# A four-layer Mamba, MoE and linear-attention block, reworked from batches of 1,024 tokens to interleaved parts of 512

## The diff under test

The whole program is written anew. A part is half a batch, 512 tokens; there are eight. Time is cut into 229 steps, each written out (no hardware loops). In a step each part takes a step of its own stage, so that up to seven parts are in work at once; a new scan starts every 16 steps. A scan step is one state of one part: two units of 128 channels by 512 tokens.

- The decays go to PSUM; the scan reads one operand from there. A second part of a batch starts from the kept end state of the first.
- C is loaded replicated over the partitions beside B. The scan's output is multiplied by C on POOL, in every fourth unit on DVE, and PE sums the 16 products in PSUM with a product by the identity. `u * D` goes to the same sum.
- The convolution is four products with shifted input, with weights multiplied by the taps beforehand.
- Top-2 experts: the 1,024 (token, expert) pairs of a part are sorted by expert into 20 tiles of 80 rows, by indirect DMA into DRAM (8 a part); each tile runs with one expert's weights, loaded for the tile, in plain float32; biases come in by a product with a one-hot row; the outputs go to DRAM and are gathered back (8 indirect DMAs a part).
- Attention and the last layer's first half are the same work on 512 tokens. The eight top-1 experts at the end are unchanged.

```diff
-        self.eng, self.sem, self.per, self.base, self.count = eng, sem, per, batch * per, 0
+        self.eng, self.sem, self.count = eng, sem, 0
...
-    NT = T // P
-    HALF = 512
-    NB = T // HALF
+    H = 512
+    NT = H // P
+    PARTS = T // H
+    NB = BATCH * PARTS
...
+    TR = 80
+    NTL = (2 * H + E * (TR - 1)) // TR
+    NP = NTL // 2
+    SCAN0 = 15
+    D_F, D_E, D_C, D_G = 18, 29, 65, 87
+    PAIR_AT = [PAIR0 + p * 8 // 5 for p in range(NP)]
+    STEPS = scan_at(NB - 1) + D_G + LAST + 1
...
-        dA = big[:, 0:4, :]
+        yacc = ps[:, 0:2, :]
+        dA = ps[:, 2:4, :]
...
-                        for b in range(NB):
-                            last = nc.gpsimd.tensor_tensor(
-                                bx[:, 2 * nn + h, b * HALF:(b + 1) * HALF], dtu[:, h, b * HALF:(b + 1) * HALF],
-                                b_rep[:, slot, b * HALF:(b + 1) * HALF], ALU.mult)
+            def inputs_of_scan(b, n):
...
+                    G.tensor_tensor(bx[:, g % UR, :], dtu[:, b % 2, h, :], bc[:, m % BCR, 0, :], ALU.mult)\
+                        .then_inc(bx_ready, 1)
+            def outputs_of_scan(b, n):
...
+                for h in range(NH):
+                    if by_dve(n, h):
+                        continue
...
+                    G.tensor_tensor(hc[:, g % UR, :], hs[:, g % UR, :], bc[:, m % BCR, 1, :], ALU.mult)\
+                        .then_inc(hc_pool, 1)
...
+        def by_dve(n, h):
+            return n % 2 == 1 and h == 1
...
-                    for tt in range(2):
-                        t = 2 * q + tt
-                        last = V.scalar_tensor_tensor(
-                            out=acc[:, t, :], in0=pz[:, q % 2, tt * DI:(tt + 1) * DI],
-                            scalar=c_tok[:, t, bass.ds(e * 2 + nn, 1)], in1=acc[:, t, :],
-                            op0=ALU.mult, op1=ALU.add)
+            def add_outputs(b, n):
+                for h in range(NH):
...
+                        mm(yacc[:, h, :], d_diag[:, h, :], u[:, h, :], start=True, stop=False)
+                    wait_hc(pe, g + 1)
+                    mm(yacc[:, h, :], ident, hc[:, g % UR, :], start=False, stop=(n == N - 1)).then_inc(acc_done, 1)
...
-                    for n, (w, x_) in enumerate(((w1_lo, x1_hi), (w1_hi, x1_lo), (w1_hi, x1_hi))):
+                    for part, bank in ((1, gate_of(j)), (0, up_of(j))):
+                        for jj in range(NJ):
+                            at = part * I + jj * IC
+                            o_ = bank[:, jj * TR:(jj + 1) * TR]
+                            mm(o_, w1_s[:, j % W1R, at:at + IC], tokens, start=True, stop=False)
+                            last = mm(o_, bias_s[:, at:at + IC], which, start=False, stop=True)
...
+            for t in range(STEPS):
+                for b, k in parts_at(t, -1):
+                    if 0 <= k < N:
+                        inputs_of_scan(b, k)
+                for b, k in parts_at(t, D_E):
+                    experts(b, k)
+                for b, k in parts_at(t, D_C):
+                    attention(b, k)
+                for b, k in parts_at(t, 1):
+                    if 0 <= k < N:
+                        outputs_of_scan(b, k)
+                for b, k in parts_at(t, D_G):
+                    dispatch(b, k)
```

More of the change, by code:

```diff
@@ new lines, in build_program @@
+        xg = sb("xg", [TR, 2, TG, D])
+        xgT = sb("xgT", [P, 2, TG * TR])
+        yo = sb("yo", [TR, 2, OG, D])
+        got = sb("got", [P, 2, NT, D])
+        x2n = sb("x2n", [P, NT, D])
+        x2nT = sb("x2nT", [P, H])
+        att = sb("att", [P, 8, H])
+        exp_k, kx, exp_q, q, v, sk, kv, skv = [att[:, j, :] for j in range(8)]
+        qk, wide_den, num, o, diff, mix, gate, res_t = exp_k, exp_q, kv, q, sk, exp_k, kx, skv
+        wide_tok = wide_den.rearrange("p (t d) -> p t d", d=D)
@@ L138, in build_program @@
                                                         ("rstd", [])))
-        res_scale = sb("res_scale", [P, 2, NT])
[L140 to L146, removed]
+        lg, mx, ixf = ({n: sb(f"{what}_{n}", [P, NT, 8]) for n in ("ffn", "moe")}
+                       for what in ("logits", "sorted", "experts"))
+        ix = {n: sb(f"indices_{n}", [P, NT, 8], U32) for n in ("ffn", "moe")}
+        sm = sb("sm", [P, 4, NT])
+        tokw = sb("tokw", [P, 4, 2, NT])
+        pair = sb("pair", [P, 2, NT, E])
+        pair_rank = sb("pair_rank", [P, 2, NT, E])
+        both_b = sb("both_b", [P, NT, E], BF16)
+        tot_f = sb("tot_f", [P, E, NT + 1])
+        cum_f = sb("cum_f", [P, E, NT + 1])
+        rk_f = sb("rk_f", [P, NT, E])
+        over = sb("over", [P, E, MAXT])
+        ntile = sb("ntile", [P, 3, E])
+        below = sb("below", [P, NTL, E])
+        emap_f = sb("emap_f", [P, 2, NTL])
+        emap = sb("emap", [P, 2, NTL], U32)
+        sel = sb("sel", [BK, 2, NTL], BF16)
+        slot_f = sb("slot_f", [P, 2, NT])
+        slot = sb("slot", [P, 4, 2, NT], U32)
+        res_scale = sb("res_scale", [P, 2, NT])
+        d0 = sb("d0", [P, NT, ED])
+        d1 = sb("d1", [P, NT, ED])
         oh_b = sb("oh_b", [P, NT, ED], BF16)
@@ L203, in build_program @@
+        side_filled = [sem(f"side_filled{n}") for n in range(2)]
+        side_read = [sem(f"side_read{n}") for n in range(2)]
         var_ready = {n: sem(f"var_ready_{n}") for n in LN}
         rstd_ready = {n: sem(f"rstd_ready_{n}") for n in LN}
[L205 to L221, removed]
+        xn_ready = {n: sem(f"xn_ready_{n}") for n in LN if n != "moe_again"}
@@ L226, in build_program @@
         dtu_ready = sem("dtu_ready")
-        acc_zero = sem("acc_zero")
-        b_loaded = [sem(f"b_loaded{n}") for n in range(4)]
+        bc_loaded = [sem(f"bc_loaded{n}") for n in range(BCR)]
         exp_ready = sem("exp_ready")
@@ L231, in build_program @@
         scan_done = sem("scan_done")
[L232 to L239, removed]
+        carried = sem("carried")
+        hc_dve = sem("hc_by_dve")
+        hc_pool = sem("hc_by_pool")
+        acc_done = sem("acc_done")
@@ new lines, in build_program @@
+        y3_ready = sem("y3_ready")
+        gap_ready = sem("gap_ready")
+        gexp_ready = sem("gap_exp_ready")
+        both_ready = sem("both_ready")
+        weights_ready = sem("token_weights_ready")
+        slot_ready = sem("slot_ready")
+        emap_ready = sem("emap_ready")
+        sel_ready = sem("sel_ready")
+        xs_scattered = [sem(f"xs_scattered{n}") for n in range(2)]
+        xg_loaded = [sem(f"xg_loaded{n}") for n in range(2)]
+        w_loaded = [sem(f"w_loaded{n}") for n in range(W2R)]
@@ new lines, in build_program, with side_bank, fill, filled @@
+        side_no = {f: n for n, f in enumerate(f for t in range(STEPS) for f in side_fills(t))}
+        def side_bank(name, b):
+            return ps[:, 6 + side_no[name, b] % 2, :]
+        def fill(pe, name, b):
+            n = side_no[name, b]
+            if n >= 2:
+                pe.wait_ge(side_read[n % 2], n // 2)
+            return side_bank(name, b)
+        def filled(eng, name, b):
+            n = side_no[name, b]
+            eng.wait_ge(side_filled[n % 2], n // 2 + 1)
+            return side_bank(name, b)
@@ new lines, in dve_units, with wait_hc, batch_part, stored_groups @@
+        def dve_units(g):
+            return sum(by_dve(j // NH % N, j % NH) for j in range(g))
+        def wait_hc(eng, g):
+            eng.wait_ge(hc_dve, dve_units(g))
+            eng.wait_ge(hc_pool, g - dve_units(g))
+        def batch_part(b):
+            return x[b // PARTS, b % PARTS * H:(b % PARTS + 1) * H].rearrange("(t p) d -> p t d", p=P)
+        def stored_groups(b, g):
+            return (b * NTL // OG + g) // 2 * 16 + 16
+        def loaded_groups(b, g):
+            return (b * NTL // TG + g) // 2 * 16 + 16
@@ new lines, in _ @@
+            pool.wait_ge(wl[0], 5 * 16)
+            pool.wait_ge(wl[1], (7 + 2 * NJ) * 16)
+            pool.wait_ge(bias_split, 2)
+            for part in range(3):
+                rows_ = slice(32 * part, 32 * part + E)
+                if part:
+                    pool.wait_ge(bias_split, 3 * part + 2)
+                G.tensor_copy(bias_s[rows_, :], bias_f[rows_, :]).then_inc(bias_split, 1)
+                G.tensor_copy(bias_of[rows_, :], numbers[0:E, 0:1]).then_inc(bias_split, 1)
+                if part < 2:
+                    pool.wait_ge(bias_split, 3 * part + 4)
+                    G.tensor_tensor(bias_f[32 * part + 32:32 * part + 32 + E, :], bias_f[rows_, :], bias_s[rows_, :],
+                                    ALU.subtract).then_inc(bias_split, 1)
@@ new lines, in dispatch @@
+            def dispatch(b, k):
+                if k == 12:
+                    pool.wait_ge(idx_ready, b + 1)
+                    pool.wait_ge(resid_ready, b + 1)
+                    if b:
+                        pool.wait_ge(scattered, (b * NT + 1) * 16)
+                    for tt in range(NT):
+                        G.indirect_dma_start(
```

(169 more changed lines are left out.)

1721 lines of the change are left out of this document (770 added, 951 removed).

## The computation

```python
x = L0_attn_x                                   # (4, 1024, 128)
x = x + mamba(layernorm(x))                     # D_INNER 256, 16 states, conv of 4 taps
x = x + moe_top2(layernorm(x))                  # 8 experts, inner 336, softmax of the 2 best
x = x + decay_attention(layernorm(x))           # 16 heads, decaying sums of k and k*v over time
x = x + moe_top1(layernorm(x))                  # own layer norm, 8 experts, inner 512, 256 places each
# mamba, the scan:
def step(h, e):
    a_t, b_t, u_t, c_t = e
    h = a_t * h + b_t * u_t[..., None]          # h: (batch, 256, 16)
    y_t = jnp.einsum('bdn,bn->bd', h, c_t)      # the sum over the 16 states, weighted by C
    return (h, y_t)
y = jnp.swapaxes(yT, 0, 1) + u * D
return y * _silu(z) @ W_out
# moe_top2: every expert on every token, the weights of all but two are zero
for e in range(E):
    h = x @ W1[e] + b1[e]
    a, g = jnp.split(h, 2, axis=-1)
    act = a * jax.nn.silu(g)
    out = out + cw[:, e:e + 1] * (act @ W2[e] + b2[e])
```

## The kernel as it stood

| what | value |
| --- | --- |
| median of 3 runs | 1302.38 us (1299.9 to 1303.71) |
| the profiled execution, its time | 1305.36 us |
| its span | 1302.6 us |
| granted TensorE clock, mean | 0.82 of full |
| PE busy | 945.6 us (73%) |
| DVE busy | 1002.9 us (77%) |
| POOL busy | 729.5 us (56%) |
| ACT busy | 572.0 us (44%) |
| chain that ended last | PE 39%, DVE 31%, issue 13%, POOL 6% |

### One profiled run, no edit

One profiled execution on the slowest core, in us unless ns is written; L12 is line 12 of the kernel. 1 busy time (PEld: TensorE's weight loads), 2 busy tenths in 40 slices (PEclk: granted clock), 3 DMA queues, 4 the chain that ended last, 5 costly groups with the idle time before them and its releaser, 6 DMA issues.

```text
span 1302.6 us, 17070 instructions
## 1 busy us (share of the span) xinstructions
PE 945.6 (73%) x4876; PEld 717.8 (55%) x4876; DVE 1002.9 (77%) x2033; ACT 572.0 (44%) x670; POOL 729.5 (56%) x406
## 2 busy tenths in 40 slices
PE   2634445678989868888888586888887779995436
PEld 1223335346767753666776444677766457783326
DVE  3289998539999997699999994999999934447411
ACT  1532220366565614755655246565661342232332
POOL 3099992039998503599983031999882341111324
PEclk9655556769999977799999876899998679997569
DMA  3211110023131100231220003132213121100011
GB/s 127 66 55 59 62 51 1 0 83 93 54 96 54 42 1 3 81 97 52 93 85 12 1 0 99 49 97 64 80 40 110 37 68 38 32 16 0 23 52 53
DMA packets 49510, 69.18 MB, mean 53 GB/s; under 512 B 4893, under 2 KB 35086, under 8 KB 49328
## 3 DMA queue, kind: packets, MB, share of 16 engines
q1 hardware_dynamic: 47264, 64.44, 16.7%
q0 software_dynamic: 2192, 4.10, 0.9%
HBM read 62.07 MB, written 9.75 MB: 55 GB/s over the span
## 4 chain that ended last, share of the span: by engine, by line
PE 39%; DVE 31%; issue 13%; POOL 6%; ACT 3%; DVEq 2%; DMA 1%; ACTq 0%; POOLq 0%
PE pm L972 12%; DVE acc L1330 8%; PE pz L1003 7%; PE pw L987 7%; DVE big L1314 5%; POOL big L497 5%; DVE x L1358 2%; PE pw L799 2%; DVE act_s L1344 2%; PE pw L810 1%; PE pz L827 1%; ACT sg L744 1%; PE pm L799 1%; PE pm L946 1%; DVE chan L1131 1%
## 5 line engine op out<-in xcount | busy, mean ns | idle before, releaser
L497 POOL TENSOR_TENSOR big<-chan,b_rep 128x512 f32<-128x512 f32 x256 | 516.4, 2053 | 158.0 <-DVE chan L1144 88.7
L1314 DVE TENSOR_TENSOR_SCAN big<-big 128x1024 f32<-128x1024 f32 x128 | 332.9, 2601 | 16.5 <-POOL big L497 9.6
L1003 PE MATMUL pz<-consts_s,big 128*128 128x128 f32 x1024 | 183.2, 322 | 153.2 <-DVE big L1314 86.5
L1003 PEld LDWEIGHTS pz<-consts_s,big 128*128 128x128 f32 x1024 | 137.8, 163 | 202.8 <-DVE acc L1330 86.8
L1330 DVE SCALAR_TENSOR_TENSOR acc<-pz,c_tok,acc 128x256 f32<-128x256 f32 x512 | 213.7, 467 | 7.2 <-PE pz L1003 7.0
L744 ACT ACTIVATE sg<-pm,b_s 112x512 f32<-112x512 f32 x192 | 127.9, 687 | 196.0 <-PE pm L972 195.2
L972 PE MATMUL pm<-x_hi,w_lo 128*112 128x512 f32 x384 | 172.7, 450 | 31.9 <-DVE act_s L1344 17.9
L987 PE MATMUL pw<-w_s,act_s 112*128 112x128 f32 x1536 | 182.0, 275 | 2.0 <-DVE act_s L1344 2.0
L987 PEld LDWEIGHTS pw<-w_s,act_s 112*128 112x128 f32 x1536 | 179.2, 192 | 6.3 <-issue 2.6
L734 ACT ACTIVATE big<-chan,neg_a 128x1024 f32<-128x1024 f32 x128 | 141.6, 1143 | 93.4 <-DVE big L1314 91.7
L1344 DVE SCALAR_TENSOR_TENSOR act_s<-pm,b_s,sg 112x512 f32<-112x512 f32 x192 | 138.3, 739 | 50.6 <-ACT sg L744 50.6
(11 more groups left out here) (228 smaller groups left out, 1115.3 us busy)
## 6 DMA issues: line engine op xcount, KB each, us to landing
b_rep<-bT_scratch SPq DMA_DIRECT2D x64, 512.0 KB, 5.5
w_s<-in_w SPq DMA_DIRECT2D x33, 336.0 KB, 3.2
w_s<-in_w SPq DMA_DIRECT2D x32, 168.0 KB, 3.2
dispatch_scratch<-big POOLq DMA_DIRECT2D x1, 2064.0 KB, 9.2
big<-dispatch_scratch SPq DMA_DIRECT2D x8, 258.0 KB, 3.1
xt<-in_x SPq DMA_DIRECT2D x4, 512.0 KB, 6.1
x<-in_x SPq DMA_DIRECT2D x4, 512.0 KB, 4.9
out_y<-rows SPq DMA_DIRECT2D x4, 512.0 KB, 3.4
```

The source lines that it names most:

```text
L497: last = nc.gpsimd.tensor_tensor(bx[:, 2 * nn + h, b * HALF:(b + 1) * HALF], dtu[:, h, b * HALF:(b + 1) * HALF], b_rep[:, slot, b * HALF:( ...
L1003: last = nc.tensor.transpose(pz[:, q % 2, tt * DI + h * P:tt * DI + (h + 1) * P], hs[:, 2 * nn + h, (2 * q + tt) * P:(2 * q + tt + 1) * P] ...
L1314: V.tensor_tensor_scan(hs[:, m, :], dA[:, m, :], bx[:, m, :], 0.0, ALU.mult, ALU.add)\
```

## Expected

The prediction took GpSimd to bound the scan steps, with PE close behind. Head 55 us, scan steps 885, tail 220 and 20 for engines' waiting on each other summed to 1180 us, range 1085 to 1290.

## On the chip

The kernel now needs 10.1% more time.

| | before | after |
| --- | --- | --- |
| median, same chip | 1303.05 us | 1433.9 us (1427.94 to 1439.24) |
| ratio, 95% interval | | 1.1006 [1.0957, 1.1055] |
| span of the profiled execution | 1302.6 us | 1437.4 us |

What follows compares the result with a forecast made beforehand.

Steps and rivals of the forecast that it cites:

- two steps of the forecast: Full scan steps, 63 at 7.5 us, and the tail of the last part, 220 us.
- The limit moves to GpSimd, 3.5 products a step at 1.65 us: Scan steps: GpSimd's 256 products with B and 192 with C make it the limit, 5.8 us a step.
- My price: GpSimd product of 512 elements: 1.65 us, between 1.2 us undisturbed and 2.05 us beside a busy VectorE.
- VectorE, put at 760 us: VectorE's remaining work near 760 us, 6 us in each of the 128 scan steps.
- A full step is 7.5 us: Scan part: 63 full steps at 7.5 us; GpSimd's products 5.8, indirect DMAs 1.4, attention 0.3.
- 20 us in all for waiting: Whole kernel: 20 us added for the engines' waiting on each other.
- 885 and 20: Scan steps together 885 us, plus 20 us for the engines' waiting on each other.
- the 29 steps with scans alone: Scan part: 29 of the scan steps run scans alone, at 5.7 us each.
- The tail of the last part takes 220 us: After the scans: routing 25, experts and gather 80, attention 40, last layer 25, final experts 50 us.
- A sorted tile costs PE about 2 us, a C sum 0.95 us: PE in a step: C sums 1.9 us, sorted tiles 2.6 at about 2 us each, rest 1.9; 6.4 in all.
- The way to slower that I named: Scan steps: GpSimd held at 2.05 us a product, full step 8.9 us, whole 1375 us; slower had chance 0.14.
- what I had as a tenth on top: Scan steps, in the slower case: lockstep waits add a tenth, scan steps then take 1,100 us.

## Afterwards

### Why the prediction was wrong

**The main cause.** The changed kernel took 1433.9 us, 131 us more than before, and mostly because of the order in which the engines take their work, not because one has too much to do. In each step ScalarE takes the silus of the expert tiles, which wait for PE, ahead of the next decays, which don't need PE; the scan waits for the decays, GpSimd for the scans, and the gating, which frees PE's banks, stands behind a scan. The scans waited 293 us for ScalarE in total. With only this order altered (both decays and both scans first, silus and gating behind them, all work kept) the kernel took 1302.9 us, as long as the one before (0.9995 of it, 0.9975 to 1.0016). That run altered ScalarE's and VectorE's orders together, and what each gave alone is not shown.

**Where the time lies.** Against the kernel before, the part from the start of the first scan to that of the last took 1043 us in place of 915, what comes behind it 347 in place of 321, and the head 48 in place of 67. With the order altered these are 923, 328 and 48. Against the forecast of 1180 us the scan part took 138 us more (1043 for 905), the tail 127 more (347 for 220) and the head 7 less (48 for 55). So two steps of the forecast failed, by about the same amount.

**"The limit moves to GpSimd, 3.5 products a step at 1.65 us": wrong in size and in kind.** The products with B and with C took 1.35 and 1.29 us. GpSimd had 4.6 us of these products in a step of 10, was busy 60% of the middle and waited 268 us for scans. With the products with C cut to an eighth (201 us off GpSimd, 104 off VectorE) the kernel took 1338.4 us, 95 less: a stage of the relay, not the limit. My price had come from a loop in which VectorE was busy with scans that read both operands from SBUF; the new scans read one from PSUM. VectorE, put at 760 us, was busy 857.8, or 6.7 us a step, which is still under the 7.5.

**"A full step is 7.5 us": the first step of the forecast that failed.** A full step is one in which scan, experts and attention of different parts all run. I summed each engine's work in it and took the largest sum, GpSimd's, plus 20 us in all for waiting. Full steps took 9.7 us in the mean of 63 (609 us where I had 472) and 10.1 in the middle. By PE, from the records of two parts in the middle: 6.4 us of work at full clock, which is what I had priced; 1.3 us more, because the granted clock was down to half for a third of the time; 2.4 us idle. The largest sum is a bound only if orders let it be reached. I had read the orders of the engines in the diff, and followed no chain through them; the chain tile, silu, decay, scan, gating can be read there.

**In such a relay it counts where work stands.** With ScalarE's table switches left out (225 us busy) the kernel took 1381.8 us, 52 less. With the C sums on PE cut to an eighth (110 us of busy time, 170 us of work at full clock) it took 1419.5 us, 14 less; the mean clock fell from 0.80 to 0.705, so that the remaining products took longer. The same sums at full length, only moved behind the expert tiles in PE's step, gave 82 us (1352.2): the wait in front of them cost more than their work. With the tiles' bias products left out (98 us of busy time, 58 us of work at full clock) it took 1386.0 us, 48 less. These stand in the chain, since the silu waits for them, and of the 56 us between the two profiled executions 26 lie behind the last scan, where PE was busy 87% of the time until the tiles were done. No cut gave back more than half of the busy time that it took away.

**The scan part came out at the forecast once the orders were mended, in part by luck.** With PE's sums moved behind its tiles too, the kernel took 1287.9 us, and from the first scan to the last it took 897 us; the forecast was 905 (885 and 20). As changed it took 1043. But two errors cancel in the 897: the 63 full steps took 8.1 us each and not 7.5 (508 us for 472), the 29 steps with scans alone 5.1 and not 5.7 (148 us for 165). What sets a full step of 8.1 us stays open: PE was busy 80% in the middle, and the C sums cut to an eighth there gave only 19 us.

**"The tail of the last part takes 220 us": the second step that failed, too short by 127.** It took 347 us, and 328 to 343 with the orders altered. I had counted the way of the last part alone. But when the last scan instruction starts, the tiles of the sixth part are not done and those of the seventh and eighth not begun: 49 of 160 tiles (296 bias products in that stretch, 6 a tile). PE was busy 181 of the 209 us that they and their company took, at a clock of 0.80; the attention, last layer and final experts behind them took 137 us, against 115 forecast. So here, other than in the scan steps, PE's work at its granted clock comes near to setting the time. With both orders altered the tail took 343 us, 123 more than forecast, and the whole 108 more than the 1180 forecast: the tail alone is what remained.

**"A sorted tile costs PE about 2 us, a C sum 0.95 us": right at full clock.** The trace gives 2.3 us a tile (gate, up and bias 254 us, down products 108, over 160) and 0.91 us a sum (234 over 256), worked out at full clock. What I had not set against it is what they replace. The dense experts took 279 and 172 us, so the sorted ones save PE 89 us of 451 only, though they handle 2.6 times fewer rows (1,600 a part for 4,096): three one-pass products over 512 columns became one plain float32 product over 80, with its own weight loads and a bias product. The transposes that the C sums replace took 135 us. PE's work as a whole rose, from about 801 to 864 us. The Trainium skill, page "TensorE: Matmul & The Clock Gate", section "Part 2: What happens when you issue a matmul", has the time of a weight load scale with its columns. The trace agrees in direction: in float32 a load of 80 columns took 179 ns, one of 112 columns 210 and one of 128 columns 228, so less than in proportion. A narrow tile does not make them shorter: the loads of the gate and up products were busy 315.0 us, the products of 80 columns behind them 320.6.

**The way to slower that I named** (GpSimd at 2.05 us a product, 1375 us) gave a time near the measured one by a mechanism that was absent: the products were faster than I took them, and what I had as a tenth on top, the engines' waits for each other, was most of the excess of the scan part. The other half of the miss, the tail, was not in it at all.

### What to carry to other kernels

If many stages are interleaved by hand, price the order and not only the work: for each engine, look for an instruction that waits for another engine and stands ahead of one that doesn't, and put the recurrence (here decay and scan) first in every engine's step. The sign here was that no engine was over 80% busy, that the waits formed a ring, and that each cut of work, on whatever engine, gave back only a part of its busy time. And count what is still undone when the longest stream ends: with a pipeline seven parts deep that was a third of the experts' work.

### What the hardware showed that I had not expected

GpSimd products over 512 elements took 1.27 us in the median beside scans that read their decays from PSUM, as if undisturbed (2.36 us for 1,024 in the kernel before), and 2.05 us in the mean beside scans with both inputs in SBUF. The other side of it: VectorE instructions on four elements a partition, with their inputs in SBUF, took as long as the GpSimd product beside them. VectorE in order of time:

```profile
880.45 0.14 DVE L1094 TENSOR_TENSOR rt_moe<-r_moe 128x4 f32<-128x4 f32 x1
880.62 1.27 DVE L1095 TENSOR_TENSOR rt_moe<-rt_moe,var_moe 128x4 f32<-128x4 f32 x1
881.93 1.20 DVE L1096 TENSOR_SCALAR rt_moe<-rt_moe 128x4 f32<-128x4 f32 x1
883.16 1.18 DVE L1097 TENSOR_TENSOR rstd_moe<-r_moe,rt_moe 128x4 f32<-128x4 f32 x1
```

GpSimd in the same stretch:

```profile
880.61 1.26 POOL L545 TENSOR_TENSOR ring<-chan,ring 128x512 f32<-128x512 f32 x1 [0.41 <-DVE ring L1137]
881.84 1.26 POOL L598 TENSOR_TENSOR att<-att 128x512 f32<-128x512 f32 x1
883.06 1.26 POOL L557 TENSOR_TENSOR ring<-ring 128x512 f32<-128x512 f32 x1
```

L1095 took 0.16 us in 26 of its 40 runs and 1.1 to 1.3 us in the other 14, and the attention's scan with both inputs in SBUF took between 1.16 and 6.12 us. The Trainium skill, page "SBUF — State Buffer", section "SBUF: two separate sides", calls the port pair that the two engines share an exclusive lock, held for a whole instruction, which a VectorE instruction with two SBUF inputs needs too. This trace agrees: the three long four-element instructions shown end within 0.1 us of the product that began before them, and so do all 14 long ones of L1095. L1096 has one tile as its input, not two, and was held alike; no run here shows why.

Less work on PE lowered its clock: with the sums cut, the granted clock in the middle fell from 0.84 and 0.83 to 0.72, and a tile product rose from 312 to 338 ns. I had expected a cut to be worth its own length.

The 173 table loads took 1283 ns each, and the next activation began about 12 ns behind all but one of them (391.29, 1.28 long, then 392.58). The Trainium skill, page "ScalarE: Activation LUTs", section "What ACT_TABLE_LOAD costs", gives the same 1283 ns and a drain of about 1380 ns besides; on neither side of the load shown is there such a gap, and the measurement decides.
